# Five pieces of an output weight loaded and split by GpSimd during the attention instead of after it

**Profiler page.** The page is one execution under the profiler, slowest core; times in us unless marked ns, Lnnn a source line. Parts: engine busy times, 40 slices in busy tenths (PEclk is TensorE's granted clock), DMA queues, the critical chain, the costliest instruction groups (busy, mean ns, idle before and its releaser), DMA issues.

```text
span 2330.6 us, 50251 instructions
## 1 busy us (share of the span) xinstructions
PE 2234.4 (96%) x18768; PEld 1627.1 (70%) x18768; DVE 1817.7 (78%) x2806; ACT 1545.4 (66%) x2751; POOL 1191.1 (51%) x1070
## 2 busy tenths in 40 slices
PE   8999999995999999999999999999999999978995
PEld 6888878871676666766666667666666666767774
DVE  4454433347999999999999999999999999747776
ACT  4333223334888888888888888888888888854231
POOL 1000001102777777777777777777777777842000
PEclk9999999997999999999999999999999999989997
DMA  7454335433222322232213222322232222155330
GB/s 258 158 182 155 119 105 174 146 129 77 44 55 45 75 45 58 45 75 45 59 45 75 45 59 45 70 50 59 45 64 56 58 45 41 21 164 184 93 96 31
DMA packets 330742, 197.78 MB, mean 85 GB/s; under 512 B 180580, under 2 KB 293380, under 8 KB 330532
## 3 DMA queue, kind: packets, MB, share of 16 engines
q1 hardware_dynamic: 320004, 157.59, 26.3%
q0 software_dynamic: 10528, 37.37, 5.3%
HBM read 128.68 MB, written 66.22 MB: 84 GB/s over the span
## 4 chain that ended last, share of the span: by engine, by line
PE 61%; ACT 12%; DVE 11%; issue 7%; POOL 5%; DMA 3%; SPq 0%; DVEq 0%; POOLq 0%; another core or an unknown queue 0%; ACTq 0%
PE projected L44 21%; PE out_acc L885 15%; PE scores_t L870 14%; PE attn_acc L1512 6%; ACT probs_t L922 5%; POOL probs_t L778 5%; PE lead_scores L858 4%; DVE scores_below L998 4%; ACT probs L913 4%; DVE piece_mins L978 3%; ACT values_hi L945 1%; DMA raw_area<-heads_scratch 1%; PE gate_up_psum L1486 1%; DVE values_lo L1018 0%; DMA row_shift_scratch<-row_shift 0%
## 5 line engine op out<-in xcount | busy, mean ns | idle before, releaser
L778 POOL TENSOR_TENSOR probs_t<-probs,probs_t 128x512 f16<-128x512 f32 (+1 forms) x960 | 1106.4, 1160 | 422.5 <-ACT probs_t L922 407.7
L913 ACT ACTIVATE probs<-scores_below,score_scales 128x512 f32<-128x512 f32 (+1 forms) x960 | 686.3, 715 | 237.8 <-DVE scores_below L998 232.0
L885 PE MATMUL out_acc<-values_hi,probs_t 128*128 128x129 f16 (+1 forms) x7680 | 808.1, 220 | 1.2 <-POOL probs_t L778 1.2
L885 PEld LDWEIGHTS out_acc<-values_hi,probs_t 128*128 128x128 f16 (+1 forms) x7680 | 623.7, 97 | 112.9 <-POOL probs_t L778 1.9
L885 PE MATMUL out_acc<-values_lo,probs_t 128*128 128x128 f16 (+1 forms) x3840 | 701.5, 218 | 0.0
L998 DVE TENSOR_TENSOR scores_below<-scores_t,row_shifts_all 128x512 f32<-128x512 f32 (+1 forms) x960 | 644.2, 675 | 45.0 <-PE scores_t L870 40.1
L978 DVE TENSOR_REDUCE piece_mins<-lead_scores 128x1 f32<-128x1024 f32 (+1 forms) x512 | 570.0, 1115 | 34.9 <-PE lead_scores L858 31.4
L922 ACT ACTIVATE probs_t<-probs 128x512 f16<-128x512 f32 (+1 forms) x960 | 589.1, 614 | 0.0
L885 PEld LDWEIGHTS out_acc<-values_lo,probs_t 128*128 128x128 f16 (+1 forms) x3840 | 377.5, 98 | 111.3
L870 PE MATMUL scores_t<-queries_pair,keys_pair 128*128 128x512 f16 (+1 forms) x1440 | 391.2, 380 | 11.8 <-DVE scores_below L998 11.5
L870 PE MATMUL scores_t<-queries_pair_more,keys_pair 128*128 128x512 f16 (+1 forms) x1440 | 389.9, 379 | 5.8 <-DVE scores_below L998 2.8
(11 more groups left out here) (172 smaller groups left out, 2146.3 us busy)
## 6 DMA issues: line engine op xcount, KB each, us to landing
queries_scratch<-q_rows SPq DMA_DIRECT2D x32, 512.0 KB, 2.9
row_shifts_all<-row_shift_scratch SPq DMA_DIRECT2D x64, 256.0 KB, 4.7
heads_scratch<-out_rows_turned SPq DMA_DIRECT2D x256, 64.0 KB, 3.7
raw_area<-heads_scratch SPq DMA_DIRECT2D x64, 256.0 KB, 2.7
fresh_area<-keys_scratch SPq DMA_DIRECT2D x16, 929.0 KB, 7.4
values_scratch<-kv_slots SPq DMA_DIRECT2D x56, 256.0 KB
fresh_area<-values_scratch SPq DMA_DIRECT2D x16, 896.0 KB
keys_scratch<-kv_slots SPq DMA_DIRECT2D x48, 256.0 KB
```

Source lines behind the costliest of these rows:

```text
L778: nc.gpsimd.tensor_tensor(pt[0:n, g % 2, c, LO, :], pe_[0:n, m % ERING, :], pt[0:n, g % 2, c, HI, :], ALU.subtract).then_inc(lo_done, 1)
L885: last = nc.tensor.matmul(oacc[:, n % 2, 0:cols], pt[0:r, g % 2, c, p, u * P:(u + 1) * P], rhs[0:r, j % 2, c, 0:cols], start=c == 0 and te ...
L913: nc.scalar.activation(pe_[0:n, m % ERING, :], dt[0:n, m % DRING, :], ACT.Exp, scale=sh.score_scale[0:n, B + b:B + b + 1]).then_inc(e_done, 1)
```

**Old kernel.**

- time before, median of 3 (lowest to highest): 2333.22 us (2332.74 to 2335.61)
- the profiled execution: its time, its span: 2332.74 us, 2330.6 us
- TensorE, VectorE, ScalarE, GpSimd busy, share of the span: 96%, 78%, 66%, 51%
- 700 to 950 us, inside `attend` (250 us): TensorE, VectorE, ScalarE, GpSimd busy: 248.12, 232.81, 213.38, 183.52 us
- granted clock in 700 to 950 us, in 2064 to 2131 us: 1.00, 0.85
- DMA moved in 2064 to 2131 us (output, batch 0): 249 GB/s
- L922, ScalarE rounds one chunk to `probs_t`: mean 614 ns
- L998, VectorE subtracts the row shift of one chunk: mean 675 ns
- L1184, GpSimd's instruction that starts the load of a `Wo` piece: mean 724 ns

**Task.**

```python
x = x + xattn(layernorm(x), ctx_4096, Wq, Wk, Wv, Wo)
x = x + ffn(layernorm(x), w_gate, s_wgate, w_up, s_wup, w_down, s_wdown, inv_gate, inv_up, inv_inter)

# xattn: x (4, 256, 512), ctx_4096 (4, 1601, 512), Wo (4096, 512), all float32
attn = softmax(einsum('bqhgd,bkhd->bhgqk', q, k) / sqrt(128))
out = einsum('bhgqk,bkhd->bqhgd', attn, v).reshape(b, q_len, 4096)
return out @ Wo
```

**Change tried.** GpSimd loads the first five pieces of `Wo` in ten halves of 256 KB into `raw_area` while `attend` runs: after its chunks of slot `u == 1` of the groups 8 to 17 it starts one load, waits for it, copies the high part and subtracts for the low part, and then goes on with its chunks. `output` then has 14 pieces left to load and split, one in each of the first 14 rounds of batch 0, where there were 19, one in each of 13 rounds and two in each of the last three.

```diff
@@ attend, gpsimd
+            def early_wo(n, half):
+
+                cols = slice(half * HID, (half + 1) * HID)
+                hi, lo = (sh.early_wo(n)[:, part * 2 * HID + half * HID:part * 2 * HID + (half + 1) * HID] for part in (HI, LO))
+                wait(pool, wo_lo, 2 * n + half - 1)
+                pool.dma_start(sh.raw[:, cols], wo[(2 * n + half) * D:(2 * n + half + 1) * D, :]).then_inc(wo_ld, 16)
+                pool.wait_ge(wo_ld, 16 * (2 * n + half) + 16)
+                nc.gpsimd.tensor_copy(hi, sh.raw[:, cols]).then_inc(wo_hi, 1)
+                pool.wait_ge(wo_hi, 2 * n + half + 1)
+                nc.gpsimd.tensor_tensor(lo, sh.raw[:, cols], hi.bitcast(F32), ALU.subtract).then_inc(wo_lo, 1)
...
                         if m is not None:
                             lo_part(m)
+                    if u == 1 and 8 <= i < 8 + HALVES:
+                        early_wo((i - 8) // 2, i % 2)
@@ attend, sync
+            sp.wait_ge(wo_lo, HALVES)
             for g in range(2):
                 sp.dma_start(sh.raw[:, g * HID:(g + 1) * HID], o_scr[g]).then_inc(sh.o_ld[g], 16)
@@ output, gpsimd
-            for n in range(W_PIECES):
-
-                wait(pool, w_lo, n - 3)
+            for n in range(EARLY, W_PIECES):
+
+                wait(pool, w_lo, n - EARLY - 3)
...
-            pool.wait_ge(w_lo, W_PIECES)
+            pool.wait_ge(w_lo, W_PIECES - EARLY)
@@ output, scalar (vector likewise, with the subtraction)
-                    for n in weights_at(b, r):
-                        act.wait_ge(w_ld[n % 4], w_loaded(n))
+                    if isinstance(b, int) and b == 0 and EARLY + r < W_PIECES:
+                        n = EARLY + r
+                        act.wait_ge(w_ld[(n - EARLY) % 4], w_loaded(n))
                         nc.scalar.activation(flat(w_split(n, HI)), flat(w_raw(n)), ACT.Copy).then_inc(w_hi, 1)
@@ output, tensor
-                    if isinstance(b, int) and b == 0:
-                        pe.wait_ge(w_lo, r + 1)
+                    if isinstance(b, int) and b == 0 and r >= EARLY:
+                        pe.wait_ge(w_lo, r - EARLY + 1)
```

More of the change, by code:

```diff
@@ L26 @@
 BLOCKS = CTX // 512
-PLACED = 5
+EARLY = 5
 TOP = 2.0 ** 14
@@ L79, in k_fit, with early_wo @@
         return self.fits[:, B + b:B + b + 1]
-    def wo_place(self, n):
+    def early_wo(self, n):
         return self.keys[:, n * 4 * HID:(n + 1) * 4 * HID] if n < 4 else self.queries[:]
@@ L713, in attend @@
         k_hi, k_lo, v_hi, v_lo = (sem(s) for s in ("k_hi", "k_lo", "v_hi", "v_lo"))
+        wo_ld, wo_hi, wo_lo = sem("wo_loaded"), sem("wo_hi"), sem("wo_lo")
         a_done, b_done, amin_done, bmin_done = (sem(s) for s in ("lead_a_done", "lead_b_done", "min_a_done", "min_b_done"))
@@ L720, in attend @@
         o_st = sh.o_st
+        HALVES = 2 * EARLY
         def wait(eng, s, value):
@@ L1074, in output @@
         sb = lambda name, shape, dt: stack.enter_context(nc.sbuf_tensor(name, shape, dt))
-        places = [sh.wo_place(n) for n in range(PLACED)] + [sh.fresh[:, k:k + 4 * HID] for k in range(0, 2 * 4 * HID, 4 * HID)]
+        places = [sh.early_wo(n) for n in range(EARLY)] + [sh.fresh[:, k:k + 4 * HID] for k in range(0, 2 * 4 * HID, 4 * HID)]
         places += [sb(f"wo_split{n}", [P, 4 * HID], F32R)[:] for n in range(len(places), PIECES)]
@@ L1126, in w_raw @@
         def w_raw(n):
-            slot = (n) % 4
+            slot = (n - EARLY) % 4
             return work[:, 2 * slot:2 * slot + 2, :]
@@ L1147, in split_order @@
             return {} if isinstance(b, int) and b == B else ahead
[L1150 to L1155, removed]
         AT_Q, AT_T, AT_GU, AT_MID, AT_TI, AT_D = (2, 4), (4, 7), (5, 8), (6, 8), (9, 11), (10, 13)
@@ L1179, in _ @@
                                     pattern=[[-1, P]], channel_multiplier=1).then_inc(id_made, 1)
-            for n in range(W_PIECES):
-                wait(pool, w_lo, n - 3)
+            for n in range(EARLY, W_PIECES):
+                wait(pool, w_lo, n - EARLY - 3)
                 if n < PIECES:
-                    pool.dma_start(w_raw(n), wo[2 * n * D:(2 * n + 2) * D, :].rearrange("(h p) n -> p h n", p=P)).then_inc(w_ld[(n) % 4], 16)
+                    pool.dma_start(w_raw(n), wo[2 * n * D:(2 * n + 2) * D, :].rearrange("(h p) n -> p h n", p=P)).then_inc(w_ld[(n - EARLY) % 4], 16)
                 elif n < PIECES + 2:
                     r = 2 * (n - PIECES) * P
-                    pool.dma_start(w_raw(n)[:, :, 0:FF], wgt[r:r + 2 * P, :].rearrange("(k p) n -> p k n", p=P)).then_inc(w_ld[(n) % 4], 16)
-                    pool.dma_start(w_raw(n)[:, :, FF:2 * FF], wut[r:r + 2 * P, :].rearrange("(k p) n -> p k n", p=P)).then_inc(w_ld[(n) % 4], 16)
+                    pool.dma_start(w_raw(n)[:, :, 0:FF], wgt[r:r + 2 * P, :].rearrange("(k p) n -> p k n", p=P)).then_inc(w_ld[(n - EARLY) % 4], 16)
+                    pool.dma_start(w_raw(n)[:, :, FF:2 * FF], wut[r:r + 2 * P, :].rearrange("(k p) n -> p k n", p=P)).then_inc(w_ld[(n - EARLY) % 4], 16)
                 else:
-                    pool.dma_start(w_raw(n), wdt.rearrange("(k p) n -> p k n", p=P)).then_inc(w_ld[(n) % 4], 16)
+                    pool.dma_start(w_raw(n), wdt.rearrange("(k p) n -> p k n", p=P)).then_inc(w_ld[(n - EARLY) % 4], 16)
             for dst, src in ((ginv[:, 0], inv_g), (ginv[:, 1], inv_u), (iinv[:], inv_i), (gscale[:, 0], s_wg), (gscale[:, 1], s_wu), (dscale[:], s_wd)):
                 pool.dma_start(dst, src.partition_broadcast(P)).then_inc(rows_ld, 16)
-            pool.wait_ge(w_lo, W_PIECES)
+            pool.wait_ge(w_lo, W_PIECES - EARLY)
             def load_x(b):
@@ L1228, in w_loaded @@
         def w_loaded(n):
-            return 16 * ((n) // 4 + 1) + (16 if PIECES <= n < PIECES + 2 else 0)
+            return 16 * ((n - EARLY) // 4 + 1) + (16 if PIECES <= n < PIECES + 2 else 0)
         @block.sync
@@ L1427, in one @@
                         ln_sums()
-                    for n in weights_at(b, r):
-                        dve.wait_ge(w_hi, n + 1)
+                    if isinstance(b, int) and b == 0 and EARLY + r < W_PIECES:
+                        n = EARLY + r
+                        dve.wait_ge(w_hi, r + 1)
                         nc.vector.tensor_tensor(flat(w_split(n, LO)), flat(w_raw(n)), flat(w_split(n, HI)).bitcast(F32), ALU.subtract).then_inc(w_lo, 1)
@@ L1481, in one @@
                             wait(pe, gate_ready, 2 * b + (t - 1))
-                            pe.wait_ge(w_lo, W_PIECES)
+                            pe.wait_ge(w_lo, W_PIECES - EARLY)
                             for k in range(2):
```

**Predicted.** TensorE was taken to bound both places where the change acts. 12.5 us gained in the output stage less 3 us lost in the attention gave 9.5 us less, 2323.7 us, 8 in 10 between 2318 and 2335.

**Effect.** The edit cost 0.55% of the run time.

The changed kernel takes 2346.84 us (median of 4, 2344.27 to 2351.05) where the kernel before takes 2332.98 us in the same series. The ratio is 1.0055, 95% interval 1.0041 to 1.0070: 13 us slower. The ratios leave out one execution of the kernel before in the second series of experiments, which took 3845 us at a granted clock of 0.555. The profiled execution is the longest of the changed kernel's 14 executions, 2357.86 us with a span of 2356.3 us, 11 us over the median. Its trace therefore shows where the time went, with amounts too large: it has 24 us lost in the attention where the whole times say about 17.

What follows compares the result with a forecast made beforehand.

Steps and rivals of the forecast that it cites:

- a detour disappears in the rings: Attention: buffer slack and GpSimd's idle time, 6.1 us, absorb each 5.4 us early load; counted 0.3 us each, 3 us.
- The length: Attention: each half keeps GpSimd from its chunks 5.4 us: 0.7 issue, about 3 load, 0.5 copy, 1.2 subtract.
- The slack: Attention: 2.3 us from four `probs`, 3.4 us from the ring of three before it, 0.44 us GpSimd idle, 6.1 us together.
- the second ring: Attention: the ring of three buffers before `probs`, said to give 3.4 us of slack.
- the sum of rings: Attention: 2.3 us and 3.4 us of buffer slack added together, with GpSimd's idle 0.44 us making 6.1 us.
- the output stage gains 12.5 us: Output stage: TensorE starts 6.1 us earlier and a second wait of 7.4 us goes; sum 13.5 us, taken as 12.5.
- The second part: End of batch 0 in the output stage: x should be loaded by then, so TensorE's 7.4 us wait goes.
- GpSimd's own part: Attention, per half: 0.7 us to issue the load, 0.5 to copy and 1.2 to subtract.
- The way to slower: Attention: 2.7 us or more of each early load reach TensorE, 27 us in all, giving 2348 us; slower had chance 0.11.
- the second slack: Attention: 3.4 us from the ring of three before `probs`; the slower case had it absent, with VectorE 93% busy.

**Why the prediction was wrong.**

The prediction was 2323.7 us, 9.5 us faster: 12.5 us gained at the output stage, 3 us lost in the attention. Measured is 13 us slower. **The main cause is that GpSimd stands still in its own stream of instructions until each early load of `Wo` has landed, and that half of these loads run beside a 900 KB load of keys or values.** With each load started one slot earlier, and everything else kept, the kernel took 2334.68 us, 4.9 us less than the kernel before on that chip by the ratio (0.9979); the changed kernel itself took 14.7 us more than the kernel before when it was run again. In that variant the loads did not land faster (2.9 to 7.2 us, against 2.7 to 5.7 us in the changed kernel); only GpSimd's waiting for them went, from 33 us to 2.6 us.

**That a detour disappears in the rings (3 us for all ten): wrong, the step that turned the sign.** A detour is what GpSimd does between two of its chunks: it starts a load, waits for it, copies and subtracts. The prediction compared its length with the slack of the ring buffers between the engines. The two terms:

- *The length.* Estimated at 5.4 us each, 3 us of it the load. In the trace the detours are 4.7 to 5.0 us long in odd groups and 5.6 to 7.7 us in even groups, where the load of keys or values is under way; the mean is 5.8 us. The mean was almost right, and the spread was what mattered: behind a slack, the short ones cannot pay for the long ones. With all ten in odd groups the kernel was 1.6 us over the kernel before, with all ten in even groups 34.6 us over it. (The 4.2 us that the prediction took as the longest time of a 512 KB load of x is the time VectorE stood idle before it read x; that load landed 4.4 us after its issue.)
- *The slack.* 6.1 us were counted, by adding the ring of four `probs` (2.3 us), the ring of three `scores_below` behind it (3.4 us) and GpSimd's idle time (0.44 us). In seven of the ten detours the attention lost the detour's length less 3.9 us: 7.70 us long cost 3.82 us, 6.64 cost 2.75, 4.86 cost 0.95, 4.91 cost 1.02, and so on. In groups 10, 14 and 16 it lost 1 to 2 us more than that. Over the 40 detours of four traces (this one, the changed kernel run again, all detours in odd groups, all in even groups) the slack was 3.9 us in 21. It was 2.0 to 2.1 us in all nine that lie in a group where ScalarE and VectorE split a piece of values in the same slots, such as 10 and 14, and 1.9 to 3.4 us in the other ten. The split may be why for the nine; it was not tried apart, and the ten stay unexplained. No detour found more slack than 3.9 us, let alone 6.1.

How the delay went around the second ring is in the timelines behind the detour of group 13 (changed kernel; first ScalarE, then TensorE's weight loads):

```profile
900.88 0.72 ACT L929 ACTIVATE probs<-scores_below,score_scales 128x512 f32<-128x512 f32 x1 [2.81 <-POOL probs_t L780]
901.51 0.61 ACT L938 ACTIVATE probs_t<-probs 128x512 f16<-128x512 f32 x1
902.03 0.34 ACT L946 ACTIVATE out_rows<-out_acc,row_factor 128x128 f32<-128x128 f32 x1
```

```profile
902.43 0.10 PEld L901 LDWEIGHTS out_acc<-values_hi,probs_t 128*128 128x128 f16 x1 [0.81 <-ACT out_rows L946]
907.55 0.10 PEld L901 LDWEIGHTS out_acc<-values_hi,probs_t 128*128 128x128 f16 x1 [0.67 <-POOL probs_t L780]
```

VectorE and the scores were not the way by which this delay reached TensorE: its longest wait for `scores_below` there is 0.3 us. ScalarE, held 2.81 us in the exponential, also empties TensorE's accumulator (`out_rows`), in order behind that exponential. TensorE waited for it, and 5 us later it waited again, for GpSimd's low parts of the group's last chunks, which GpSimd was still catching up on. The other four odd groups show the same two waits, 0.6 to 0.8 and 0.7 us. Both links go around the second ring, and the sum of rings left both out. In groups 10 and 14 TensorE also waited 2.0 us for `scores_below`, so there a part came by VectorE too. That these links set the 3.9 us is read from the trace; no run moved the emptying of the accumulator away from behind the exponential. TensorE has no time to catch up (busy 248 of 250 us before), so each wait stays in the total.

**That the output stage gains 12.5 us: wrong by a factor of three.** The output part of the change alone, with the attention as before, was 3.7 us faster (ratio 0.9984). TensorE did start 6.1 us earlier, as said. The second part, another 7.4 us from the wait for x, was the mis-sized term. It took TensorE's work on batch 0 to remain 46.0 us, and in the changed kernel's trace it took 52.2 us. Two windows of that trace and the one of the kernel before that answers to the first (columns: us, busy time of TensorE, its weight loads, VectorE, ScalarE and GpSimd with instructions, granted clock, DMA share, GB/s):

```profile
2100.10:2106.10 6.00, 5.58 (x14) 4.48 (x15) 1.12 (x3) 1.41 (x3) 2.77 (x4) 0.54 0.74 250
2148.10:2154.10 6.00, 4.72 (x18) 3.45 (x16) 2.31 (x5) 1.89 (x3) 0.00 (x0) 0.84 0.56 175
```

```profile
2076.10:2082.10 6.00, 5.46 (x17) 4.34 (x18) 4.08 (x6) 3.31 (x5) 2.17 (x3) 0.66 1.02 366
```

The first four pieces took 14.3 us to the start of the fifth, against 12.9 before: 0.55 us of the difference is a wait for heads, and the clock is at 0.54 right after the start, against 0.66 before. Towards the end TensorE waited 2.0 us for the heads of a late piece, and the last two pieces (24 matmuls) then took 7.3 us at a granted clock of 0.84, against 5.5 us at 1.00. The heads were late because their load, started at 2137.2 us, took 6.7 us to land, and ScalarE waited 3.44 us for it. It was started just behind the last weight load and six rows of parameters (2132.9 to 2136.8 us). In the kernel before the long load of heads at that place, 8.2 us, is one that is needed only after batch 0. That these loads hold each other up is likely and was not tried apart. An order in which ScalarE splits the heads first, with the loads one slot ahead, was not told apart in whole times (ratio 0.9977 against 0.9979): 4.7 us of the wait then stood at x. Of the 6.1 us won at the end of batch 0 the trace has 4.3 us left at the end of the kernel.

**That GpSimd's own part was priced right: yes.** 0.57 us to start a load, 0.60 to copy, 1.26 to subtract, against 0.7, 0.5 and 1.2. This 2.4 us did no measurable harm where it was not joined with the wait (ratio 0.9979 with the loads one slot earlier, 0.9984 without any of that work).

**The way to slower: right in kind.** It said that the second slack is absent, 27 us would be lost and the time be 2348 us; measured 2346.84 us. But it blamed VectorE, which was at most a part of the link and only behind some detours, and it kept the 12.5 us of gain. By the whole times about 17 us were lost (13 plus 3.7) and 4 gained, so that the two times agree is in part luck.

**To carry to other kernels.**

A load in the stream of an engine that feeds a pipeline must be started one step before it is waited for. The engine's work of 2.4 us, ten times, cost nothing measurable, and the same work joined with its wait cost 17 us in all. Before placing a side load, look at what the other queues start in that stretch: a 256 KB load that lands in 2.9 us took up to 5.7 us beside a 900 KB one. Look also at what else the engines do in that slot: where a piece of values was split, the same detour found 2 us of slack instead of 3.9. And slack in a chain of rings is not their sum: take every instruction that stands in order behind the blocked one, ask who waits for it, and use the shortest of these ways.

**What the hardware showed unexpectedly.**

- The spread of the landing time was even and odd, not random: the waits on the load in the changed kernel, in order, were 5.2, 2.4, 3.2, 2.5, 4.2, 2.4, 4.3, 2.2, 4.6 and 2.4 us, and with all ten loads in even groups all were between 3.8 and 5.5 us.
- Starting TensorE 6 us earlier in the output stage did not bring back the clock: 0.54 in its first 6 us there, against 0.66 in the kernel before, after a shorter idle time (7.05 us against 13.16 us). The idle time alone does not decide it: of seven traces with 7.05 us of it, six have 0.51 to 0.56 in these first 6 us, and the one of the kernel that leaves the early pieces out has 0.73. What the clock takes here was not tried apart.
